# The inputs of the Hadamard feed-forward part: x taken four batches ahead of the down weights, with double buffers, and the second fold on GpSimd

**Trace summary.** The page is one execution under the profiler, slowest core; times in us unless marked ns, Lnnn a source line. Parts: engine busy times, 40 slices in busy tenths (PEclk is TensorE's granted clock), DMA queues, the critical chain, the costliest instruction groups (busy, mean ns, idle before and its releaser), DMA issues. The chain is left out here.

```text
span 3625.4 us, 54519 instructions
## 1 busy us (share of the span) xinstructions
PE 3284.1 (91%) x19769; PEld 2516.2 (69%) x19770; DVE 1941.2 (54%) x4740; ACT 1329.4 (37%) x2944; POOL 771.4 (21%) x845
## 2 busy tenths in 40 slices
PE   6999999999999999976976899999999867999995
PEld 6888988887888888853434556555555445787774
DVE  3555665567666766642144445555666554444445
ACT  0444434443444444432112434444555452122120
POOL 1333322222222112124142333342222000000000
PEclk7999989999999999998987999999999878999998
DMA  5211211111111001024341000000000011000001
GB/s 192 54 54 54 54 53 30 36 36 30 30 36 36 24 24 30 12 105 144 134 139 36 3 2 3 17 16 16 8 5 5 2 47 36 12 12 12 23 12 46
DMA packets 110616, 146.80 MB, mean 40 GB/s; under 512 B 23712, under 2 KB 72864, under 8 KB 109288
## 3 DMA queue, kind: packets, MB, share of 16 engines
q1 hardware_dynamic: 95904, 110.80, 9.5%
q0 software_dynamic: 14480, 32.91, 3.0%
HBM read 100.55 MB, written 42.08 MB: 39 GB/s over the span
## 5 line engine op out<-in xcount | busy, mean ns | idle before, releaser
L554 ACT ACTIVATE probs_w<-probs_w,low_w 128x256 f32<-128x256 f32 (+1 forms) x512 | 242.9, 475 | 589.2 <-DVE low_w L599 589.2
L1896 DVE TENSOR_REDUCE mx_n<-bank 128x6 f32<-128x768 f32 (+1 forms) x256 | 279.7, 1093 | 177.3 <-PE bank L1692 112.8
L1823 ACT ACTIVATE probsT_n<-bank 128x768 f32<-128x768 f32 (+1 forms) x256 | 235.6, 920 | 288.3 <-PE bank L1704 288.1
L572 DVE TENSOR_TENSOR probsT_lo_w<-bank,probsT_hi_w 128x384 fp32r<-128x384 f32 (+1 forms) x256 | 159.7, 624 | 124.8 <-ACT probsT_hi_w L537 123.8
L518 PE MATMUL bank<-wo_hi_w,oT_hi_w 128*128 128x512 f32 x512 | 211.5, 413 | 2.1 <-issue 2.1
L518 PE MATMUL bank<-wo_lo_w,oT_hi_w 128*128 128x512 f32 x512 | 204.4, 399 | 0.0
L518 PE MATMUL bank<-wo_hi_w,oT_lo_w 128*128 128x512 f32 x512 | 204.4, 399 | 0.0
L582 DVE TENSOR_SCALAR probs_w<-probs_w,inv_w 128x256 f32<-128x256 f32 (+1 forms) x512 | 188.0, 410 | 20.8 <-issue 0.9
L225 POOL CAST wo_hi_w<-staging_w 128x512 fp32r<-128x512 f32 x64 | 40.0, 624 | 640.9 <-PE bank L518 640.9
L1704 PEld LDWEIGHTS bank<-qT_n,kT_n 50*128 50x128 f32 x1024 | 81.1, 195 | 120.2 <-issue 79.6
L450 PE MATMUL bank<-xT_lo_w,wq_hi_w 128*128 128x512 f32 x512 | 162.1, 398 | 0.0
(11 more groups left out here) (362 smaller groups left out, 8191.1 us busy)
## 6 DMA issues: line engine op xcount, KB each, us to landing
expert_rows<-ctxT_hi_w SPq DMA_DIRECT2D x20, 512.0 KB, 4.4
work_m<-expert_rows SPq DMA_DIRECT2D x40, 256.0 KB, 2.6
expert_products<-work_m POOLq DMA_DIRECT2D x40, 256.0 KB, 2.6
staging_w<-in_L_attn_Wq SPq DMA_DIRECT2D x32, 256.0 KB, 2.9
expert_table<-ctxT_hi_w SPq DMA_DIRECT2D x16, 512.0 KB, 5.5
staging_w<-in_L_attn_Wo SPq DMA_DIRECT2D x32, 256.0 KB, 2.6
staging_w<-in_L_xattn_Wq SPq DMA_DIRECT2D x32, 256.0 KB, 2.7
staging_w<-in_L_xattn_Wo SPq DMA_DIRECT2D x32, 256.0 KB, 2.6
```

The costliest lines, as they stand in the source:

```text
L554: last = act.activation(pr, pr, ACT.Exp, bias=low[:, n % ROUNDS_OF_PROBS, tile:tile + 1], scale=-1.0, accum_out=den[:, n % ROUNDS_OF_PROBS ...
L572: return dve.tensor_tensor(dst, src, hi.bitcast(FP32), ALU.subtract)
L1823: act.activation(probsT[:, turn_ % SLOT_PAIRS, :, 0:cols], scoreT[:, :, 0:cols], ACT.Exp, scale=SCALE)\
L1896: dve.tensor_reduce(to.rearrange("p t h -> p h t"), seen, AX.X, ALU.max).then_inc(s["scores_read"], 1)
```

**Old kernel.**

- time, median of 3: 3619.62 us (3618.91 to 3626.66)
- profiled execution, its own time: 3627.23 us
- span of its trace: 3625.4 us
- TensorE (matmul) busy: 3284.1 us, 91%
- VectorE busy: 1941.2 us, 54%
- ScalarE busy: 1329.4 us, 37%
- GpSimd busy: 771.4 us, 21%
- `hadamard_inputs`, first to last instruction: 2925.53 to 3008.00 us
- first matmul work of the stage behind: 3016.49 us

**Computes.**

```python
def fwht(x):                       # Walsh-Hadamard over the last dim, normalised
    h = 1
    while h < n:
        x = x.reshape(-1, n // (2 * h), 2, h)
        a, b = (x[:, :, 0, :], x[:, :, 1, :])
        x = jnp.stack([a + b, a - b], axis=2).reshape(-1, n)
        h *= 2
    return x / jnp.sqrt(n)
x = fwht(x * SU_ug) / SCALE                                   # n = 512
x_up = x @ W_up.T * (Wscale_ug[:INTER] * SCALE)               # INTER = 2048
x_gate = x @ W_gate.T * (Wscale_ug[INTER:] * SCALE)
x = jax.nn.silu(x_gate) * x_up
x = fwht(x * SU_dp) / SCALE                                   # n = 2048
x = x @ W_down.T * (Wscale_dp * SCALE)
```

**Modification.** The loop becomes twelve steps. Step k takes the turning and first fold of batch k (k below 8), the matrix product and the hi/lo split of batch k-2 (steps 2 to 9), and pair k-4 of the weight chunks (steps 4 to 11). The scaling of the four loaded pieces stands in steps 1, 2 and 3 (one, one, two). TensorE turns x from where it lies, with no copy of it by ScalarE. The signed x, the once folded x and the folded x have two buffers each. GpSimd does the second fold; the drains between the folds are gone.

```diff
--- before.py
+++ after.py
@@ -2006,20 +2006,22 @@
+    AHEAD = 4
     with ExitStack() as c:
         sb = lambda name, shape: c.enter_context(nc.sbuf_tensor(name, shape, FP32))
         rows = sb("down_rows", [P, DC, INTER])
         sign, scale = sb("sign_up", [P, DC]), sb("scale_down", [P, DC])
-        half, folded = sb("half_turned", [P, DC, SEQ]), sb("folded", [P, DC, SEQ])
-        chip.sequence_buffers(c, "h")
-        xs, xT = chip.xs, chip.xT
+        half, once, folded = (sb(n, [P, 2, DC, SEQ]) for n in ("half_turned", "folded_once", "folded"))
         s = {n: c.enter_context(nc.semaphore(f"{n}_h")) for n in (
-            "small_loaded", "scaled", "ready", "copied", "folded", "xs_ready", "hi_ready", "lo_ready",
+            "small_loaded", "scaled", "copied", "once_ready", "folded", "hi_ready", "lo_ready",
             "xT_ready", "xT_copied", "down_ready", "down_copied", "h_ready", "h_copied", "pair_read", "y_ready")}
         rows_loaded = [c.enter_context(nc.semaphore(f"rows_loaded{o}_h")) for o in range(DC)]
         turn, had, xbank, ybank = chip.bank[0:2], chip.bank[2:4], chip.bank[4:6], chip.bank[6:8]
         h128 = chip.const[:, C_HAD:C_HAD + P]
         block = c.enter_context(nc.Block())
+        PAIRS_OF_CHUNKS = MC // 2
+        steps = [(k if k < BATCH else None, k - 2 if 2 <= k < BATCH + 2 else None, k - AHEAD if k >= AHEAD else None)
+                 for k in range(AHEAD + PAIRS_OF_CHUNKS)]
 
         @block.sync
         def _(sp):
@@ -2032,81 +2034,87 @@
 
         @block.tensor
         def _(pe):
-            for b in range(BATCH + 1):
-                chunks = (2 * b, 2 * b + 1) if b < BATCH else ()
-                if b < BATCH:
-                    pe.wait_ge(s["xs_ready"], b + 1)
+            for x, y, d in steps:
+                if x is not None:
                     for j in range(2):
-                        if b >= 1:
-                            pe.wait_ge(s["xT_copied"], 2 * b - 1 + j)
+                        if x >= 1:
+                            pe.wait_ge(s["xT_copied"], 2 * x - 1 + j)
                         for i in range(4):
                             cc, t = 2 * j + i // 2, i % 2
-                            last = pe.transpose(xbank[j][:, P * i:P * i + P], xs[:, t, cc * P:(cc + 1) * P], chip.ident)
+                            last = pe.transpose(xbank[j][:, P * i:P * i + P], chip.x[:, x * TILES + t, cc * P:(cc + 1) * P], chip.ident)
                         last.then_inc(s["xT_ready"], 1)
-                if b == 0:
-                    pe.wait_ge(s["scaled"], DC)
-                for m in chunks:
-                    if m >= 2:
-                        pe.wait_ge(s["down_copied"], m - 1)
-                    for o in range(DC):
-                        last = pe.transpose(turn[m % 2][:, P * o:P * (o + 1)], rows[:, o, m * P:(m + 1) * P], chip.ident)
-                    last.then_inc(s["down_ready"], 1)
-                if b >= 1:
-                    pe.wait_ge(s["folded"], b)
+                if d is not None:
+                    if d == 0:
+                        pe.wait_ge(s["scaled"], DC)
+                    for m in (2 * d, 2 * d + 1):
+                        if m >= 2:
+                            pe.wait_ge(s["down_copied"], m - 1)
+                        for o in range(DC):
+                            last = pe.transpose(turn[m % 2][:, P * o:P * (o + 1)], rows[:, o, m * P:(m + 1) * P], chip.ident)
+                        last.then_inc(s["down_ready"], 1)
+                if y is not None:
+                    pe.wait_ge(s["folded"], y + 1)
                     for j in range(2):
-                        if b >= 2:
-                            pe.wait_ge(s["lo_ready"], 2 * b - 3 + j)
+                        if y >= 1:
+                            pe.wait_ge(s["lo_ready"], 2 * y - 1 + j)
                         for i in range(2):
-                            last = pe.matmul(ybank[j][:, i * SEQ:(i + 1) * SEQ], h128, folded[:, 2 * j + i, :],
+                            last = pe.matmul(ybank[j][:, i * SEQ:(i + 1) * SEQ], h128, folded[:, y % 2, 2 * j + i, :],
                                              start=True, stop=True)
                         last.then_inc(s["y_ready"], 1)
-                if b >= 1 and chunks:
-                    pe.wait_ge(s["pair_read"], b)
-                for m in chunks:
-                    pe.wait_ge(s["down_copied"], m + 1)
-                    pe.matmul(had[m % 2][:, :], h128, down[:, m, :], start=True, stop=True).then_inc(s["h_ready"], 1)
+                if d is not None:
+                    if d >= 1:
+                        pe.wait_ge(s["pair_read"], d)
+                    for m in (2 * d, 2 * d + 1):
+                        pe.wait_ge(s["down_copied"], m + 1)
+                        pe.matmul(had[m % 2][:, :], h128, down[:, m, :], start=True, stop=True).then_inc(s["h_ready"], 1)
 
         @block.scalar
         def _(act):
             copy = lambda dst, src, **k: act.activation(dst, src, ACT.Copy, **k)
-            copy(xs[:, :, :], chip.x[:, 0:TILES, :]).then_inc(s["xs_ready"], 1)
             act.wait_ge(s["small_loaded"], 32)
-            for b in range(BATCH + 1):
-                if b < BATCH:
-                    if b >= 1:
-                        act.wait_ge(s["folded"], b)
+            for k, (x, y, d) in enumerate(steps):
+                if x is not None:
+                    if x >= 2:
+                        act.wait_ge(s["once_ready"], x - 1)
                     for j in range(2):
-                        act.wait_ge(s["xT_ready"], 2 * b + j + 1)
+                        act.wait_ge(s["xT_ready"], 2 * x + j + 1)
                         for i in range(2):
                             cc = 2 * j + i
-                            last = copy(half[:, cc, :], xbank[j][:, i * SEQ:(i + 1) * SEQ], scale=sign[:, cc:cc + 1])
+                            last = copy(half[:, x % 2, cc, :], xbank[j][:, i * SEQ:(i + 1) * SEQ], scale=sign[:, cc:cc + 1])
                         last.then_inc(s["xT_copied"], 1)
-                if b + 1 < BATCH:
-                    copy(xs[:, :, :], chip.x[:, (b + 1) * TILES:(b + 2) * TILES, :]).then_inc(s["xs_ready"], 1)
-                if b == 0:
-                    for o in range(DC):
-                        act.wait_ge(rows_loaded[o], 16)
-                        copy(rows[:, o, :], rows[:, o, :], scale=scale[:, o:o + 1]).then_inc(s["scaled"], 1)
-                for m in (2 * b, 2 * b + 1) if b < BATCH else ():
-                    act.wait_ge(s["down_ready"], m + 1)
-                    copy(down[:, m, :], turn[m % 2][:, :]).then_inc(s["down_copied"], 1)
-                if b >= 1:
+                for o in ((), (0,), (1,), (2, 3))[k] if k < AHEAD else ():
+                    act.wait_ge(rows_loaded[o], 16)
+                    copy(rows[:, o, :], rows[:, o, :], scale=scale[:, o:o + 1]).then_inc(s["scaled"], 1)
+                if d is not None:
+                    for m in (2 * d, 2 * d + 1):
+                        act.wait_ge(s["down_ready"], m + 1)
+                        copy(down[:, m, :], turn[m % 2][:, :]).then_inc(s["down_copied"], 1)
+                if y is not None:
                     for j in range(2):
-                        act.wait_ge(s["y_ready"], 2 * b + j - 1)
-                        copy(y_hi[:, 2 * j:2 * j + 2, (b - 1) * SEQ:b * SEQ],
+                        act.wait_ge(s["y_ready"], 2 * y + j + 1)
+                        copy(y_hi[:, 2 * j:2 * j + 2, y * SEQ:(y + 1) * SEQ],
                              ybank[j][:, :].rearrange("p (c q) -> p c q", c=2), scale=float(DIM ** -0.5))\
                             .then_inc(s["hi_ready"], 1)
-                if b < BATCH:
-                    act.wait_ge(s["h_ready"], 2 * b + 1)
-                    copy(down[:, 2 * b, :], had[0][:, :]).then_inc(s["h_copied"], 1)
+                if d is not None:
+                    act.wait_ge(s["h_ready"], 2 * d + 1)
+                    copy(down[:, 2 * d, :], had[0][:, :]).then_inc(s["h_copied"], 1)
+
+        def fold(engine, dst, src, two):
+
+            src, dst = src.rearrange(two, two=2), dst.rearrange(two, two=2)
+            engine.tensor_tensor(dst[:, 0], src[:, 0], src[:, 1], ALU.add)
+            return engine.tensor_tensor(dst[:, 1], src[:, 0], src[:, 1], ALU.subtract)
+
+        @block.gpsimd
+        def _(pool):
+            for x in range(BATCH):
+                pool.wait_ge(s["once_ready"], x + 1)
+                if x >= 2:
+                    pool.wait_ge(s["y_ready"], 2 * x - 2)
+                fold(pool, folded[:, x % 2, :, :], once[:, x % 2, :, :], "p (two a) q -> p two a q").then_inc(s["folded"], 1)
 
         @block.vector
         def _(dve):
-            def fold(dst, src, two):
-
-                src, dst = src.rearrange(two, two=2), dst.rearrange(two, two=2)
-                dve.tensor_tensor(dst[:, 0], src[:, 0], src[:, 1], ALU.add)
```

(32 more changed lines are left out.)

**Predicted.** VectorE was taken to set the stage's end, with TensorE close behind. 16.2 us spared less 4 and 3 us lost gave about 9 us, the stage ending near 2999: 3611 us, 3605 to 3618 in 8 of 10 cases.

**Effect.** The edit hardly moved the run time (-0.39%).

The changed kernel takes 3610.24 us (median of 9 runs, 3603.52 to 3613.69), the kernel before 3626.53 us beside it (9 runs, 3614.44 to 3630.66). The ratio is 0.9961, with a 95% interval of 0.9951 to 0.9972, so 14 us less (10 to 18). Timed once more on another occasion the ratio was 0.9971 (0.9960 to 0.9983).

The account below looks back on a forecast made before the run.

Parts of the forecast that it names:

- the relief of VectorE: Stage's stretch from 2947.33 to 3008.00: 16.2 us of VectorE's 60.7 us go to GpSimd or into its idle time.
- its losses: Against the 16.2 us: about 4 us for a later first butterfly and about 3 us in the steps behind it.
- seven second folds to GpSimd: VectorE's busy part of the stage: seven folds of 1.38 us leave it for GpSimd, 9.7 us.
- three first folds: VectorE's busy part of the stage: three first folds move into its idle time before the weights are ready, 4.1 us.
- two `y_lo` pairs: VectorE's busy part of the stage: two pairs move into its idle time before the weights are ready, 2.4 us.
- The later first butterfly: Start of the weights' work: ScalarE's scaling about 2.3 us later, plus a product of x in front; about 4 us later.
- The steps behind it: Steps with x, y and weights at TensorE's 5.64 us, low clock and a bare chain at the end: about 3 us lost.
- its low clock behind the wide butterfly: TensorE starts at its low clock again after idling, as in a 3.75 us product; part of the 3 us loss.
- a bare chain at the end: The last two steps are only product, copy, butterfly in sequence; part of the 3 us loss.
- The way to the other side: GpSimd and VectorE block each other in SBUF, eight 2.5 us folds return as waits: about 3627 us; slower had 0.05.

**Why the prediction was right.**

**The main cause.** The kernel got faster because VectorE set the end of this stage and was given less to do in the part that it fills. That part begins with the first butterfly, its first operation on the down weights, until which it waits for them to be loaded and scaled. From there to the stage's end its work fell from 59.4 to 40.5 us and that stretch from 60.7 to 45.9 us; the stage as a whole went from 83.4 to 73.3 us. The forecast was 3611 us, a gain of about 9 us; measured were 3610.24 us, and 10.1 us in the stage.

**How much of it is luck.** The mechanism and the gain in the stage were forecast; the agreement of the totals within 1 us is in part luck. The forecast started from a kernel before of 3619.62 us, and beside the changed kernel that one took 3626.53 us, so the medians differ by 16.3 us. And the forecast's 16.2 - 4 - 3 = 9 us measured 18.8 - 4.7 - 4.0 = 10.1 us: it put the relief of VectorE 2.6 us too low and its losses 1.7 us too low.

**What VectorE was spared.** The forecast said 16.2 us: seven second folds to GpSimd (9.7), and three first folds (4.1) and two `y_lo` pairs (the two operations of one batch, 2.4) into the time ahead of the first butterfly. That is a miscount of the new order. In the step of the first pair of weights, the first fold of batch 4 and the `y_lo` of batch 2 also stand ahead of the butterfly on VectorE, so four first folds and three pairs left the stretch, as the trace has it. At the forecast's own prices that is 9.7 + 5.5 + 3.6 = 18.8 us, and the work fell by 18.9 us.

Each of the two parts of the change was tried alone. With the new order but the second fold on VectorE the stage took 75.95 us (7.4 us gained); with GpSimd's fold, double buffers and x in place but the old order it took 77.8 us (5.6 us). Their sum, 13.0 us, lies within the 10.1 to 13.5 us measured for both together, so whether they overlap was not shown. With x turned in place alone the stage stayed at 83.4 us, as forecast; what the double buffers are worth was not tried by itself.

**The later first butterfly.** Forecast was 4 us, from ScalarE's later scaling and from a product of x ahead of the weights' own; measured 4.7 us (27.4 instead of 22.7 us after the stage's start). The last 1 MB piece was scaled 20.6 us after the stage's start instead of 17.7, which is 3.0 us, and from there to the first butterfly it took 6.8 instead of 5.1 us, with the product of batch 2 (3.65 us) in between. In a second trace of the same kernel the scaling was done at 19.7 us and the first butterfly came at 24.8 us, 5.1 us behind it, and the stage took 70.5 us: TensorE was at its full clock by then and that product took 1.97 us. At the low clock the product could not be saved by moving it: with the first pair's product in front of it, the pair took 3.78 instead of 1.91 us and the first butterfly came at 27.5 us. This part of the gain depends on TensorE's clock, which the prediction treated as one size.

**The steps behind it.** Forecast was a loss of about 3 us to TensorE's steps of 5.64 us, to its low clock behind the wide butterfly, and to a bare chain at the end. Measured is a stretch shorter by 14.8 us where 18.8 us were taken out, a loss of 4.0 us. VectorE's printed waits in the stretch rose from 1.6 to 6.0 us, 2.1 us of them ahead of the last butterflies and 2.4 us behind the first butterfly of width 4, where the product took 3.20 us instead of 1.89. TensorE's steps shrank to 5.19 us, which was not foreseen; with x turned in place alone they were 5.20 us.

**The way to the other side.** The forecast named GpSimd and VectorE holding each other up as the strongest way to a slower kernel. That effect is real and not small. A first fold beside GpSimd took 1.75 us instead of 0.68 us, and was back at 0.69 us when GpSimd's fold was taken away with the same loads going on. With four useless folds on GpSimd beside VectorE's last butterflies these took 9.96 instead of 6.93 us, with no loads. It did not cost the change much because of where it falls: in the front, where VectorE has time, and later beside `y_lo` and the butterfly of width 1, which read one operand from PSUM and are not held up. When the products of x were put one step later, GpSimd's folds came to lie beside VectorE's additions of two SBUF operands, and the stage went from 73.3 to 80.3 us, 4.6 us of it in five stretched operations. The Trainium skill (SBUF — State Buffer, Who interferes with whom) states that the ports which VectorE shares with GpSimd are an exclusive lock, that a VectorE instruction with two SBUF inputs contends with a GpSimd instruction that reads SBUF, and that one with at most one SBUF input does not, outside the 2-port perf modes. The traces agree, with the numbers just given: additions of two SBUF operands were stretched on both engines, and `y_lo`, with one operand in SBUF, kept its 1.29 us beside a fold on GpSimd.

**What stays open.** The medians differ by 16.3 us and the ratio stands for 14 us (10 to 18), the stage for 10.1 to 13.5 us. In the trace of the changed kernel the stage also starts 12.5 us sooner than in that of the kernel before, after identical work. The wide attention far ahead of it had its last output product start between 1577.7 and 1588.1 us in 14 traces; in two traces of the changed kernel at 1577.7 and 1581.1 us, in two of the kernel before at 1587.4 and 1587.9 us, and in variants of the changed kernel, with the same work up to there, at 1581.9 to 1588.1 us. From 200 to 500 us the granted clock was 1.00 in the changed kernel's first trace and 0.98 in that of the kernel before. So TensorE's clock ahead of the stage is at least a part of the scatter. Whether it also favours the changed program was not settled.

**What to carry to other kernels.**

Where one engine fills a stage behind a load, first look for its work that needs nothing of the load and do it during the load: here the new order alone gave 7.4 of the stage's 83.4 us. Work moved to GpSimd is worth having where VectorE meanwhile runs operations with an operand in PSUM, or is idle; with the products and folds one step later the stage was 7 us longer, 4.6 us of it from additions of two SBUF operands on both engines at once. Count what stands ahead of the first dependent step in each engine's own order: the forecast missed one fold and one `y_lo` pair there, 2.6 us. And whatever is put in front of that step delays all of it. Here it was 3.0 us of later scaling; having VectorE scale the last piece early brought the stage from 70.5 to 69.7 us where TensorE had its full clock ahead of the first pair, a difference that two single traces do not establish, and done behind one more of its waits it gained nothing.

**What the runs showed of the hardware.**

VectorE and GpSimd, both adding two SBUF operands, take turns operation by operation: 128x512 took 1.75 us on VectorE (0.68 alone) and 1.71 us on GpSimd (1.27 alone), 128x2048 beside 128x512 took 3.19 to 3.34 and 3.30 us (2.28 and 1.25 alone). With one of VectorE's operands in PSUM both kept their times (1.29 us for the two operations of a `y_lo` pair, 1.27 us for one of a fold).

TensorE's clock in a stretch of short pieces with pauses is not the same from one execution to the next: with the same instructions it was at 0.50 (1.2 GHz) from 9.9 to 13.9 us after the stage's start in one trace, and at 1.00 (2.4 GHz) from 9.3 us in the other. The same product took 3.65 and 1.97 us, and the stage differed by 2.8 us, of which 1.0 us was there when the last piece had been scaled.
